# A recurrent mixer and a gated FFN on one core: one low-rank pass for gate and up, gate tiles moved into the recurrence, a start with eight transposes in flight

## What was changed

1. **Start.** PE waits for the identity (`f_id`) instead of all constants. The first four normalised tiles have a buffer each, the first eight transposes go to seven PSUM banks (`xtp_first`), the first of them again for the eighth. DVE normalises all four, then takes all eight low parts. ACT prepares weight 1 behind the eight copies instead of ahead of them. PE multiplies zeros 36 times before the first transpose and three times after each pair. The loads of the low-rank matrices move from the head of SP's list to tiles 0, 1 and 3.
2. **Low rank.** Both matrices stand side by side, so a pass makes gate's and up's rows of one chunk: four passes, none between the tiles. Their parts come out in another order than the FFN uses; SP writes them to memory in slot 2 and reads them back in slots 8 to 15.
3. **Tail.** ACT takes |pre-activation of dt| directly (`size`) and its exp (`exp_size`); DVE keeps one operation a tile (`positive`). One table set is loaded ahead that has both exp and ln. Gate weights 2 and 3 are converted on POOL. All four early gate tiles keep their products in PSUM (`early_bank`), and no gate tile is finished here. The last timestep store is waited for in slot 4, not at the block's end.
4. **Slot 0.** Tanh and product of the four early gate tiles, between the scans, into `gout[0]`, `gout[1]`, and two further buffers (`gate_to`); their stores stand in SP's slot 1.

The diff, cut to its core (indentation shortened by twelve spaces):

```diff
+WARM, WARM_MORE = 36, 3
...
+early_bank = (main1, xtp0, xtp1, misc0)
...
+xtp_first = [b[:, :].rearrange("p (a b) -> p a b", b=P)
+             for b in (xtp0, xtp1, misc0, misc1, main1, main2, main0)] + [xtp[0]]
...
-        for dst, src in ((ident, ident_in), (wx_sb, wx), (cw, convw), (cb, convb), (bd, bdt), (al, alog),
-                         (dsk, dskip)):
+        sp.dma_start(ident[:], ident_in).then_inc(f_id, 16)
+        for dst, src in ((cw, convw), (cb, convb), (wx_sb, wx), (bd, bdt), (al, alog), (dsk, dskip)):
             sp.dma_start(dst[:], src).then_inc(f_const, 16)
-        for m in range(2):
-            for r in range(3):
-                sp.dma_start(araw[:, m * HK:(m + 1) * HK, r * LR:(r + 1) * LR],
-                             lr_a[m]).then_inc(f_a, 16)
-        for r in range(4):
-            sp.dma_start(braw[r * LR:(r + 1) * LR, :], g_b).then_inc(f_b, 16)
...
+            if u < 2:
+                sp.dma_start(araw[:, :, u * LR:(u + 1) * LR], lr_a[u]).then_inc(f_a, 16)
+            if u == 3:
+                for r in range(4):
+                    sp.dma_start(braw[r * LR:(r + 1) * LR, :], g_b).then_inc(f_b, 16)
...
-        store_dt(C - 1, 0)
-        store_gate(0)
-        store_dt(C - 1, 1)
-        store_dt(C - 1, 2)
-        store_gate(1)
-        store_dt(C - 1, 3)
-        store_gate(2)
+        for g in range(G):
+            store_dt(C - 1, g)
         for b in range(3):
-            sp.wait_ge(f_ds[b], LEAD + 16 * (6, 5, 5)[b])
+            sp.wait_ge(f_ds[b], LEAD + 16 * 5)
...
+        def size(w):
+            k = (C - 1) * G + w // J
+            act.wait_ge(f_z, LEAD + 6 + w + 1)
+            if w < 2 * J:
+                act.wait_ge(f_dt, LEAD + min(k - 1, G * (C - 1)))
+            else:
+                act.wait_ge(f_dv, LEAD + k - 1 - G * (C - 1))
+            act.activation(ab[:, k % 2, w % J, :], misc[((DT + 2) * (C - 1) + 2 + w) % 2][:, :], ACT.Abs,
+                           bias=bd[:, w:w + 1], scale=1.0 / WS).then_inc(f_nab, 1)
+
+        def exp_size(w):
+            k = (C - 1) * G + w // J
+            act.wait_ge(f_nab, LEAD + (C - 1) * DT + w + 1)
+            act.activation(ab[:, k % 2, w % J, :], ab[:, k % 2, w % J, :], ACT.Exp, scale=-1.0
+                           ).then_inc(f_ex, 1)
+
...
-        for w in range(2):
-            weight_high(w)
+        weight_high(0)
         for h in range(2 * TPC):
             high(h)
+        weight_high(1)
...
-        low_high(3)
+        low_high(0)
         gate_high(1, gout[:, 1, :])
         rms_root(C - 1)
+        act.preload_act_table_set("natural_log_exp_and_others")
         turn_ts(C - 1)
-        low_high(4)
-        for w in range(DT):
-            exp(C - 1, w)
-            if w == 7:
-                gate_tanh(0)
-            if w == 12:
-                gate_tanh(1)
-            if w % J == J - 1:
-                log(C - 1, w // J)
-            if w in (4, 9, 14):
-                low_high((4, 9, 14).index(w) + 5)
-        gate_tanh(2)
+        low_high(1)
+        for w in range(DT + 1):
+            if w < DT:
+                size(w)
+            if w:
+                exp_size(w - 1)
+                if w % J == 0:
+                    log(C - 1, w // J - 1)
+            if w in (5, 12):
+                low_high(2 if w == 5 else 3)
         act.wait_ge(s_dt[0], LEAD + 32)
+        act.wait_ge(f_u, LEAD + LAST)
+        act.wait_ge(f_sm, LEAD + C)
         for j in range(2):
             act.activation(decay[j][:, :], dtb[:, 0, j, :], ACT.Exp, scale=aneg[:, j, 0:1]).then_inc(s_dec, 1)
-        act.wait_ge(z_in, LEAD + 64)
-        gate_high(2, gr[:, :])
-        gate_high(3, gr_next[:, :])
...
+
+        def positive(w):
+            k = (C - 1) * G + w // J
+            v.wait_ge(f_pre, LEAD + (C - 1) * DT + w + 1)
+            v.wait_ge(f_ds[k % 3], LEAD + 16 * (k // 3))
+            v.tensor_scalar(mx[k % 3][:, w % J, :], misc[((DT + 2) * (C - 1) + 2 + w) % 2][:, :],
+                            bdw[:, w:w + 1], 0.0, ALU.add, ALU.max).then_inc(f_z, 1)
 
         def dt_sum(g):
             k = (C - 1) * G + g
             v.wait_ge(f_ln, LEAD + k + 1)
+            v.wait_ge(f_z, LEAD + 6 + J * g + J)
             v.scalar_tensor_tensor(mx[k % 3][:, :, :], mx[k % 3][:, :, :], 1.0 / WS, ab[:, k % 2, :, :],
                                    ALU.mult, ALU.add).then_inc(f_dv, 1)
...
-        scaled(0, 0)
-        scaled(0, 1)
         for t in range(TPC):
-            low(2 * t)
-            low(2 * t + 1)
-            if t + 2 < TPC:
-                scaled(0, t + 2)
-        v.wait_ge(f_const, LEAD + 112)
+            scaled(0, t)
+        for h in range(2 * TPC):
+            low(h)
...
-            negative(C - 1, w)
-            if w in (5, 10, 15):
-                low_low(4 + w // 5)
-            if w == 8:
-                gate(0)
+            positive(w)
+            if w in (6, 13):
+                low_low(2 if w == 6 else 3)
             if w in (6, 10, 14):
                 dt_sum((w - 6) // 4)
-            if w == 13:
-                gate(1)
         dt_sum(G - 1)
-        gate(2)
...
-        gate_low(2, gr[:, :])
-        gate_low(3, gr_next[:, :])
+        pool.wait_ge(z_in, LEAD + 64)
+        for half, src in ((2, gr[:, :]), (3, gr_next[:, :])):
+            pool.tensor_scalar(src, src, WS, None, ALU.mult).then_inc(z_sc, 1)
+            pool.wait_ge(z_sc, LEAD + half + 1)
+            pool.tensor_copy(gw[1][:, 0, half % 2 * T:(half % 2 + 1) * T], src).then_inc(z_hi, 1)
+            gate_low(half, src)
...
-                for side, rows in enumerate((4 * LR, 3 * LR)):
-                    mm = pe.matmul((xtp0, xtp1)[r % 2][0:rows, :], a4[:, m * HK + k, 0:rows], xx[:, c, side, k, :],
+                for side, rows in enumerate((4 * LR, 2 * LR)):
+                    mm = pe.matmul((xtp0, xtp1)[r % 2][0:rows, :], a4[:, k, 0:rows], xx[:, r, side, k, :],
                                    start=(k == 0 and side == 0), stop=(k == HK - 1 and side == 1),
                                    skip_group_check=True)
             if b == HK:
...
-            if h == 0:
-                least(pe, z_g, u - 1)
+            if u in (1, 2) and h == 0:
+                pe.wait_ge(f_xl, LEAD + 2 * TT + u + 2)
+            if u == 3 and h == 0:
+                pe.wait_ge(f_nab, LEAD + LAST - 1)
             if u == 0 and h % 4 == 0:
                 pe.wait_ge(z_lo, LEAD + h // 4 + 1)
             for part, side in ((0, 0), (0, 1), (1, 0)):
-                mm = pe.matmul(bank[(u + 1) % 2][:, :], gw[0][:, part, h * P:(h + 1) * P], xx[:, u, side, h, :],
+                mm = pe.matmul(early_bank[u][:, :], gw[0][:, part, h * P:(h + 1) * P], xx[:, u, side, h, :],
                                start=(h == 0 and part + side == 0), stop=(h == HK - 1 and part == 1),
...
-        pe.wait_ge(f_const, LEAD + 112)
+        def warm(n):
+            for _ in range(n):
+                pe.matmul(ssm[:, :], zero[:, 0:P], zero[:, :], start=True, stop=True, skip_group_check=True)
+
         pe.wait_ge(f_z, LEAD + 1)
+        warm(WARM)
+        pe.wait_ge(f_id, LEAD + 16)
         for h in range(2 * TPC):
             turn_x(h)
+            if h % 2:
+                warm(WARM_MORE)
...
-            if u in LOW_AT:
-                low_rank(LOW_AT[u], 0, HK)
-        low_rank(4, 0, HK)
+        low_rank(1, 0, HK)
         turn_sm(C - 1)
+        def between(m):
+            if m < 2 * DT and m // HK % 2 == 0:
+                low_rank(2 + m // HK // 2, m % HK, m % HK + 1)
+            elif m < 2 * DT:
+                gate_product(m // HK // 2, m % HK)
+            else:
+                gate_product(2 + (m - 2 * DT) // HK, m % HK)
+
         for w in range(DT):
             dt_product(C - 1, w)
-            for m in range(3 * w, 3 * w + 3):
-                if m // HK % 2 == 0:
-                    low_rank(5 + m // HK // 2, m % HK, m % HK + 1)
-                else:
-                    gate_product(m // HK // 2, m % HK)
-        for h in range(HK):
-            gate_product(EARLY - 1, h)
+            for m in range(2 * w, 2 * w + 2):
+                between(m)
+        for m in range(2 * DT, 6 * HK):
+            between(m)
...
+def gate_from(u):
+    return early_bank[u] if u < EARLY else bank[u % 3]
+
+def gate_to(u):
+    return (bb[:, 2 * B_PAIRS, :], wor[:, :])[u - 2] if u in (2, 3) else gout[:, u % 2, :]
+
+def gate_ex(u):
+    return ev if u in (1, 3) else ex
+
+def gates_in(s):
+    return tuple(range(EARLY)) if s == 0 else (s - 1 + EARLY,) if s - 1 + EARLY < GATES else ()
 
...
                 load_gate(half, gr[:, :])
-            u = s - 2 + EARLY
-            if EARLY - 1 <= u < GATES:
+            for u in gates_in(s - 1) if s else ():
                 w, c = divmod(u, C)
                 sp.wait_ge(z_g, LEAD + u + 1)
-                sp.dma_start(gs_s[w // J, c, :, w % J, :], gout[:, u % 2, :]).then_inc(z_st[u % 2], 16)
```

(37 more changed lines are left out.)

133 lines of the change are left out of this document (63 added, 70 removed).

## What the kernel has to compute

```python
xn = layernorm(x)                                  # x: 2048 tokens x 1024
x_, gate = split(xn @ W_in.T)                      # 2 x 2048 channels
x_ = silu(conv4(x_))                               # causal, 4 taps, over tokens
ts, B, C = split(x_ @ W_x.T)                       # 64, 16, 16 columns, each rms-normalised
dt = softplus(ts @ W_dt.T + b_dt)
state = state * exp(dt * A) + (dt * x_) * B        # scan over tokens, 16 states per channel
y = sum_n(state_n * C_n) + x_ * D
s = (y * silu(gate)) @ W_out.T
# a quantised FFN: q holds integers 0..15
qlinear(x, q, scale, A, B) = x @ ((q - 7.5) * scale * 0.005).T + 0.02 * (x @ A @ B)
g = silu(qlinear(silu(qlinear(xn, gate..)) * qlinear(xn, up..), down..))
out = x + s * g
```

## Baseline

| | us |
|---|---|
| median of 3 runs | 2741.14 (2740.27 to 2741.88) |
| the profiled execution | 2742.86 |
| its span, first to last instruction | 2741.1 |
| busy: PE, DVE, POOL, ACT | 2650.1, 2393.4, 1999.0, 1584.7 |

### Profiler output for the unedited kernel

How to read it: one execution, slowest core, us unless ns; L and a number is a source line. 1 busy time by engine, 2 the same in 40 slices (tenths; PEclk the granted TensorE clock), 3 DMA queues, 4 the chain that set the end, 5 groups by cost and what they waited for, 6 DMA issues and landing times.

```text
span 2741.1 us, 41647 instructions
## 1 busy us (share of the span) xinstructions
PE 2650.1 (97%) x14980; PEld 1529.4 (56%) x14980; DVE 2393.4 (87%) x2900; ACT 1584.7 (58%) x2657; POOL 1999.0 (73%) x957
## 2 busy tenths in 40 slices
PE   6999999899999999999999999989999998999999
PEld 3545555355555555555555555556666665565644
DVE  5978887699999998888888888899999999999920
ACT  4445535666666667777777777755555555444500
POOL 2302223188899898989898988989899898999811
PEclk9999999999999999999999999999999998999999
DMA  7755476244555545454454546565654657666541
GB/s 247 236 177 192 143 261 212 102 164 149 179 174 179 182 129 160 128 157 135 140 153 139 155 124 171 177 187 133 164 145 134 166 132 242 180 180 186 157 126 58
DMA packets 338798, 449.10 MB, mean 164 GB/s; under 512 B 170592, under 2 KB 181088, under 8 KB 334496
## 3 DMA queue, kind: packets, MB, share of 16 engines
q1 hardware_dynamic: 338592, 446.43, 54.5%
HBM read 312.39 MB, written 133.96 MB: 163 GB/s over the span
## 4 chain that ended last, share of the span: by engine, by line
PE 36%; DVE 29%; issue 10%; POOL 2%; DMA 1%; SPq 1%; ACT 0%; DVEq 0%; POOLq 0%; ACTq 0%
DVE inj L1555 16%; DVE ysum L1575 9%; PE main_bank L1794 7%; PE main_bank L1796 7%; PE xtp_turned L1752 6%; PE main_bank L1870 4%; PE misc_bank L1796 4%; PE misc_bank L1794 4%; PE misc_bank L1870 2%; POOL inj L1699 1%; DVE work L1609 1%; DMA gs_s<-work 1%; PE main_bank L1805 1%; DVE us L1584 1%; DVE xa L1620 1%
## 5 line engine op out<-in xcount | busy, mean ns | idle before, releaser
L1699 POOL TENSOR_TENSOR inj<-dd,bb 128x2048 f32<-128x2048 f32 x255 | 1156.8, 4537 | 170.1 <-PE xtp_turned L1752 169.2
L1752 PE MATMUL xtp_turned<-ident,inj 128*128 128x128 f32 x4096 | 626.3, 276 | 39.8 <-DVE inj L1555 30.5
L1555 DVE TENSOR_TENSOR_SCAN inj<-ssm_decay,carry,inj 128x512 f32<-128x512 f32 x512 | 651.7, 1273 | 2.8 <-ACT ssm_decay L1405 2.2
L1555 DVE TENSOR_TENSOR_SCAN inj<-main_decay,carry,inj 128x512 f32<-128x512 f32 x512 | 648.3, 1266 | 1.5 <-ACT main_decay L1405 1.3
L1752 PEld LDWEIGHTS xtp_turned<-ident,inj 128*128 128x128 f32 x4096 | 504.1, 142 | 253.1 <-DVE inj L1555 79.1
L1575 DVE SCALAR_TENSOR_TENSOR ysum<-xtp_turned,cT,ysum 128x512 f32<-128x512 f32 x707 | 517.1, 732 | 94.8 <-PE xtp_turned L1752 94.0
L1405 ACT ACTIVATE main_decay<-dd,aneg 128x512 f32<-128x512 f32 x511 | 351.4, 688 | 386.4 <-DVE inj L1555 386.0
L1405 ACT ACTIVATE ssm_decay<-dd,aneg 128x512 f32<-128x512 f32 x511 | 352.5, 690 | 302.7 <-DVE inj L1555 301.6
L1794 PE MATMUL main_bank<-xx,work 128*128 128x512 f16 x936 | 354.8, 379 | 0.2 <-ACT work L1418 0.2
L1796 PE MATMUL main_bank<-xx,work 128*128 128x512 f16 x936 | 354.8, 379 | 0.0
L1712 POOL TENSOR_TENSOR ysum<-ysum,work 128x512 f32<-128x512 f32 x239 | 305.8, 1280 | 10.5 <-ACT work L1451 10.5
(11 more groups left out here) (210 smaller groups left out, 3953.1 us busy)
## 6 DMA issues: line engine op xcount, KB each, us to landing
bb<-bt_s SPq DMA_DIRECT2D x128, 512.0 KB, 6.0
work<-w_s SPq DMA_DIRECT2D x48, 512.0 KB, 3.9
work<-in_gu_q SPq DMA_DIRECT2D x88, 256.0 KB, 3.4
u_s<-inj SPq DMA_DIRECT2D x64, 256.0 KB, 4.4
dd<-dt_s SPq DMA_DIRECT2D x32, 512.0 KB, 7.6
gs_s<-work SPq DMA_DIRECT2D x64, 256.0 KB, 6.4
us<-u_s SPq DMA_DIRECT2D x60, 256.0 KB, 5.6
gs<-gs_s SPq DMA_DIRECT2D x60, 256.0 KB, 6.4
```

The costliest lines, as they stand in the source:

```text
L1555: v.tensor_tensor_scan(inj[:, s % RING, j, :], decay[j % 2][:, :], inj[:, s % RING, j, :], carry[:, step % G * J + j, n:n + 1], ALU.mult, ...
L1699: pool.tensor_tensor(inj[:, e % RING, :, :], dub[:, step % 2, :, :], bb[:, e % (2 * B_PAIRS):e % (2 * B_PAIRS) + 1, :].broadcast_to([P, J, ...
L1752: mm = pe.transpose(turned[t % 2][:, j * P:(j + 1) * P], inj[:, s % RING, j, t * P:(t + 1) * P], ident[:, :])
```

## Expected

PE was taken to bound the projection tiles and DVE the recurrence, with no full engine in the tail. -6.7 - 10.4 - 13.5 + 10.6 = -20.0 from the median 2741.14 gave 2721.1 us, range 2713 to 2730.

## Measured

New time over old: 0.9909, so faster.

The kernel takes 2716.54 us after the change (median of four runs, 2714.22 to 2718.44) against 2741.51 before (four runs, 2740.27 to 2742.32). The ratio is 0.9909, 95% interval 0.9892 to 0.9926: 25 us faster. The forecast was 2721.1. The profiled execution took 2717.45 with a span of 2715.7, 25.4 less than the span before.

What follows compares the result with a forecast made beforehand.

Steps and rivals of the forecast that it cites:

- the wait for a gate store: Recurrence, slot 1: DVE waits 7 to 9 us on a gate store, once, and is full afterwards.
- PE's end of the tail: Tail: PE, rather than ACT or DVE, is the last engine to end it, near 518 us.
- the passes: Projection tiles: no low-rank pass remains between tiles 60 and 62.
- tile 18: Projection tiles: the prediction is wrong if tile 18 is less than 4 us ahead.
- The start: Start to early tiles: earlier, faster first product, partly lost again by tile 14; -6.7 us, bounds -3 and -9.3.
- DVE's four normalisations of 0.77: Start: four normalisations of 0.77 us each end at 18.9, letting the first product start at 23.7, 6.4 earlier.
- if the empty products hold the fast clock: Start: with PE's clock kept fast, the first product is also 2.9 us shorter, PE 9.3 ahead at tile 1.
- Three passes: Tiles 60 to 62, PE-bound: three low-rank passes of 3.46 us go altogether; -10.4 us, bounds -9 and -11.
- The tail: First timestep product to first scan: 42.8 us against 56.3, set by PE; -13.5 us, bounds -17.8 and -8.
- The first slots: Recurrence start: three moved gate tiles and a wait for store 2 delay gate 5; +10.6 us, bounds +4 and +16.
- PE's slow return: Recurrence, slot 1: after idling 8 us PE returns on the slow clock, put at 1.6 us before gate 5.
- Rival (d): Recurrence from slot 2: every second gate waits for a store's landing; slower, 2755 us at a landing of 8.0; 4 in 100.

Runs made afterwards that it cites:

- e6: Changed kernel without the empty products before and between PE's first transposes: 2713.83 us, 0.9903 of the kernel before.
- e1: Changed kernel with the second low-rank matmul over all 128 columns of its weights instead of 64: 2715.05 us, 0.9906 of the kernel before.
- e5: Changed kernel with POOL's first operation waiting for DVE's fourth normalisation: 2719.00 us, 0.9921 of the kernel before.
- e8: Changed kernel with POOL's sum of group 15 waiting until DVE finished the last projection tile: 2715.38 us, 0.9902 of the kernel before.
- e11: Changed kernel plus e1, e4, e5, DVE's low parts one product later, ACT's low-rank copy and root before gate weights, POOL's group-15 sum behind last statistics: 2701.43 us.
- e3: Kernel before, with only the second matmul of each timestep product over 128 rows, the added ones zero: 2732.39 us, 0.9973.
- e2: Changed kernel with the second matmul of each timestep product over 64 rows again: 2723.30 us, 0.9940 of the kernel before.
- e4: Changed kernel with SP storing the four early gate tiles at slot 0's end, ahead of slot 1's load: 2712.07 us, 0.9899 of the kernel before.

## Afterwards

### Why the prediction came out nearly right

The total was 4.6 off and inside the range, but by two missing terms that partly cancel. That is luck: with -8.6 alone the forecast of 2721.1 would have become 2712.5, outside its range of 2713 to 2730. Of its marks, the wait for a gate store, PE's end of the tail, the passes and tile 18 came as written; the first product came at 25.75 instead of 24, and the first timestep product at 470.55 instead of 476.3, because the two missing terms stand ahead of it.

**The start** (-6.7): -7.2 from tile 1 to 13, -6.5 at tile 14, -8.1 at tile 18. The step "DVE's four normalisations of 0.77" failed: the fourth took 2.62 beside POOL, and the first product came 2.0 later than worked out. At tile 14 PE was 6.5 ahead, as forecast (6.7), but by another way: it had 7.2 to lose from, not 9.3, lost 0.7, not 2.6, and waited there for POOL's weight (PE L894 at 112.20, idle 0.57, released by POOL L802), not for DVE. The step "if the empty products hold the fast clock" was needless by e6 and not safe by e1: in five profiles of the same start PE was only 5.3 to 5.6 ahead at tile 1.

The slowed operations are of two kinds, one-input `TENSOR_SCALAR` (L623, L732) and a `TENSOR_TENSOR` of two tiles in on-chip memory (L647, L664); each met a running POOL operation and ended up to 0.6 behind it, and each was back at 0.16 to 0.81 once POOL was moved (e5, e8, e11). The Trainium skill, SBUF — State Buffer, Who interferes with whom, has this rule: such DVE operations and POOL's share one pair of ports, and who starts first holds it to its end. The traces agree, 2.88 against 0.16 being the plainest row. They agree the other way round too: POOL's L818, on 12 columns, takes 0.21 as a rule, but 2.94 at 106.83 in the changed kernel, beside a DVE operation of two inputs that had started at 106.56 and lasted 3.13. The prediction did not weigh that rule, though POOL's row lay beside the normalisations.

**Three passes** (-10.4): -10.9 between tiles 60 and 63, of which e3 assigns 0.85 to the rows of the timestep products; 10.0 is theirs.

**Rows, no term**: -8.6. The kernels also differ in an edit that the description and the cut diff of the change leave out: in the second matmul of each timestep product `wd[0:R, 1, ...]` became `wd[:, 1, ...]`, 128 rows instead of 64, the added ones set to zero by a `memset` on DVE. I had read it as equal work, and that step failed. e2 and e3 show both directions: 0.20 a pair, 7.4 and 8.3 between tiles 18 and 60.

**Behind tile 63, no term**: +4.8. Three links: a DVE operation of 3 columns held up 2.7 by POOL, a copy on ACT behind a transfer (2.1), and low-rank passes 1.68 longer for their 64 columns, where I had costed them at the old 3.46. e11 removes all three, moves the square root besides, and gets 5.1 back. The two sizes of matmul cost alike: 128 with 64 by turns takes 0.33 for each matmul where 128 with 96 takes 0.22. The Trainium skill, TensorEngine Tiling (Array Packing), Key Properties, says that changing the tiling mode drains TensorE; the same page, under Available Configurations, lists 64 rows or columns as modes of their own, and none of 96. The traces fit this, at 0.2 for each pair, and with 96 counting as 128; that the time is a drain no run here shows.

**The tail** (-13.5): -13.1. The stall at product 9 was 1.76 (2.0 worked out) plus a slow stretch; the one at 15 was 0.7; the one at 11 did not come. The slow stretch was 1.5 long (488.02 to 493.00, where two products take 3.5). The low-rank parts took 1.74 instead of 1.50 for a product and the gate parts 1.73 instead of 1.93, two errors of one size: the sum had each pair of timestep matmuls at the old 0.64 instead of 0.43, and each low-rank matmul at 0.22 instead of 0.33.

**The first slots** (+10.6): +9.4. The wait for store 2 was 7.71 (7.9 worked out), gate tile 4 stood at 20.9 (21.3), gate tile 5 at 28.2 (30.6). The 1.6 for PE's slow return (said to be half of the first tile's 2.9, which is 1.4) did not reach DVE: between the two gates it took 7.4, where 7.8 + 1.6 were worked out, though the granted clock was 0.77 there (534.6 to 542.0). e4 shows 5.8 of it to be the order of SP; the 3.6 left hold e4's own wait of 2.33 and the work of three gate tiles between scans, which no run tells apart. Rival (d) did not come: the other waits for gate stores are five, 1.9 us together over all slots.

### What to carry to other kernels

Read a diff for the sizes of matmuls too: an array that takes 128 rows or columns and then 64 pays about 0.2 us for each pair (512 columns wide, fp16), and filling up to 128, with zeros (e3) or with a product that was left out (e1), leaves a matmul at the 0.22 us of a full one. Before moving work in time, look at what POOL runs then: a DVE operation of 0.16 us can last as long as POOL's. Where several engines finish a stage together, repair all late links before judging one.

### What was not expected of the hardware

- 128 and 96 columns by turns cost nothing (0.216 a matmul), 128 and 64 cost 0.11 more for each.
- Transposes packed without gaps reach their fast duration by themselves by 21.3 in e6; with empty products ahead of them the granted clock still fell to 0.67 in e11, and in five kernels with the start of the changed one the first tile took 6.9 to 7.0 us instead of 5.34.
- Tile 18 started anywhere from 139.99 to 147.45 in kernels with the same code up to there, mostly by when a weight arrived for tile 17 or 18, which is as much as most single edits are worth.
